# Hybrid attention, expert FFN and convolution block: order of the convolution's fill and drain, zeroing of the second FFN's rows, and products of ones in TensorE's waits

### What does this kernel compute?

```python
x = x + attention(layernorm(x))      # linear attention, 16 heads, x is (2, 2048, 128) f32
x = x + ffn(layernorm(x))            # FFN 1
x = x + convolution(layernorm(x))    # dynamic 31-tap convolution over the running mean
x = x + ffn(layernorm(x))            # FFN 2, the same weights

def ffn(x):                          # T = 4096 tokens, 8 experts, 2 choices a token
    logits = layernorm(x) @ router_w.T
    top_v, top_i = top_k(logits, 2)
    pos = cumsum(onehot(top_i)) - 1             # rank of the token among its expert's hits
    slot = expert * 1280 + pos                  # 1280 rows an expert, later hits dropped
    buf = zeros(8 * 1280 + 1, 128); buf[slot] = x[tokens]
    h = silu(g) * u                             # g, u = split(buf @ w12.T)
    y = h @ w3.T
    out[tokens] += y[slot] * weight
```

### What does the change do?

- Attention: for the two groups after which `keys` runs, the ranks (`count`) are computed between the query and key products.
- The eight zero fills of `slots[1]` are issued after the first row loads of FFN 1. The first row load of each FFN is split, and its first chunk has a semaphore of its own. w12 and w3 have separate semaphores.
- Fill: z's moments and rows of group 1 come after the subtractions and exponentials of group 0; the taps of group 0 are loaded after all sends of FFN 1.
- Drain: the last group's projection has its own bank, group 6's `choose`, `count` and `place` move behind group 7's `divide`, and GpSimd splits the weights of FFN 2 one turn earlier.
- `stir(n)` issues n products of ones, 128x128 by 128x512 in bf16, into a bank that nothing reads, in TensorE's waits.

```diff
@@ sync
+                eng.dma_start(xb[0][:, 0:CH, :], slots_v[r][0][:, 0:CH, :]).then_inc(s["first_rows"], 16)
+                eng.dma_start(xb[0][:, CH:CT, :], slots_v[r][0][:, CH:CT, :]).then_inc(xb_loaded[0], 16)
+                load_rows(0, 1, r)
+                if r == 0:
+                    for e in range(E):
+                        eng.dma_start(slots_v[1][e], unused).then_inc(s["zero_late"], 16)
...
-                        load_weights(i + 1, b)
+                        load_w12(i + 1, b)
                         load_rows(i + 1, b, r)
+                        load_w3(i + 1, b)
...
             x_again(0)
             store_means(0, 0)
+            for n in range(2):
+                eng.wait_ge(sent[n], sent_by(E // 2, 0))
+            x_again(1)
             eng.wait_ge(s["consts_pool"], 5)
             load_taps(0, 0)
@@ gpsimd, drain
-                if old:
-                    scatter(*row(g - 2), 1, range(0, 3 if g == NG else 4 if late else 8))
+                if old and g != NG:
+                    scatter(*row(g - 2), 1, range(0, 4 if late else 8))
...
                 if g == NG:
-                    scatter(*row(g - 2), 1, range(3, 6))
+                    scatter(*row(g - 2), 1, range(0, 3))
...
                 if g == NG:
-                    scatter(*row(g - 2), 1, range(6, 8))
-                    split_weights(0, 0, 1)
+                    scatter(*row(g - 2), 1, range(3, 8))
...
+                if g == NG - 1:
+                    eng.wait_ge(s["prod_ready"], eighth(*row(g - 1), 7))
+                    for b in range(2):
+                        split_weights(0, b, 1)
@@ scalar, fill
-                z_rows(*row(1))
                 exp(*row(0), 1)
                 exp(*row(0), GT - 2)
                 exp(*row(0), GT - 1)
+                z_rows(*row(1))
@@ vector
                 if late:
                     divide(*row(g - 1))
+                if g == NG:
+                    choose(chain, *row(g - 2), 1)
...
                     v_moments(chain, *row(g - 1))
+                if g == NG:
+                    place(chain, *row(g - 2), 1)
...
+                if g < 0:
+                    eng.wait_ge(x_back[g + 2], 16)
+                    moments(chain, "z", at_x(g + 2), 1.0, LN_EPS)
@@ tensor
+                if between is not None:
+                    count(*row(between), 0)
...
+            def stir(n):
+                for _ in range(n):
+                    eng.matmul(bank[3][:, :], ones[:, 0:P], share[:, :], start=True, stop=True)
+
+            def stir_while_scattering(r):
+                i, q = B - 1, GPB - 1
+                for n in range(GT * TOPK):
+                    eng.wait_ge(s["last_scatters"], GT * TOPK * r + n + 1)
+                    stir(5)
+                eng.wait_ge(scattered[q % 2], rows_moved(i, q, r))
+                stir(8)
...
+                if not n and g > GPB - 2:
+                    stir(4)
                 router(*row(g), 0)
...
-                    keys(1, n)
+                    keys(1, n, between=g)
                     add_kv(1, n - 1)
-                count(*row(g), 0)
+                else:
+                    stir(4 if g + 2 in ALL else 7)
+                    count(*row(g), 0)
+                if not n and g + 1 in ALL:
+                    stir(6)
...
+            stir_while_scattering(0)
             experts(0)
...
+            def stir_while_routing(i, q):
+                stir(4)
+                for name, r in (("var_v", 0), ("rstd_v", 0), ("v_normed", 0), ("x_convolved", 0), ("var_r", 1), ("rstd_r", 1)):
+                    eng.wait_ge(s[name], grp(i, q, r))
+                    stir(5)
```

More of the change, by code:

```diff
@@ L224, in hybrid_block @@
             "var_r", "rstd_r", "xf_ready", "xf_copied", "ids_ready", "xfT_ready", "xfT_copied", "logits_ready",
-            "hits_ready", "gap_ready", "gap_risen", "gap_exp", "pos_ready", "routed",
-            "w_high", "w_split", "xbT_ready", "xbT_copied", "xbT_high", "xbT_low", "g_ready", "u_ready", "silu_ready", "hid_ready",
+            "last_scatters", "hits_ready", "gap_ready", "gap_risen", "gap_exp", "pos_ready", "routed",
+            "first_rows", "w_high", "w_split", "xbT_ready", "xbT_copied", "xbT_high", "xbT_low", "g_ready", "u_ready", "silu_ready", "hid_ready",
             "y_ready", "y_copied", "ids_copied",
@@ L239, in hybrid_block @@
         x_back = [sem(f"x_back{n}") for n in range(NG)]
-        w_loaded = [sem(f"w_loaded{n}") for n in range(2)]
+        w12_loaded = [sem(f"w12_loaded{n}") for n in range(2)]
+        w3_loaded = [sem(f"w3_loaded{n}") for n in range(2)]
         xb_loaded = [sem(f"xb_loaded{n}") for n in range(2)]
@@ L327, in att_sets, with v_bank @@
             return 2 if i == B - 1 and q else 1
+        def v_bank(i, q):
+            return bank[0 if (i, q) == (B - 1, GPB - 1) else 6]
         def row(g):
@@ L349, in _, with load_w12, load_w3 @@
         def _(eng):
-            for m in (w_loaded, xb_loaded, ci_stored, taps_loaded):
+            for m in (w12_loaded, w3_loaded, xb_loaded, ci_stored, taps_loaded):
                 for n in range(2):
[L352 to L356, removed]
+                    eng.sem_inc(m[n], 16 * SEED * {id(taps_loaded): 8}.get(id(m), 1))
+            def load_w12(i, b):
+                eng.dma_start(w12_sb[b][:, :], w12T[bass.ds(i * 2 + b, 1)].squeeze(0)).then_inc(w12_loaded[b], 16)
+            def load_w3(i, b):
+                eng.dma_start(w3_sb[b][:, :, :], w3T[bass.ds(i * 2 + b, 1)].squeeze(0)).then_inc(w3_loaded[b], 16)
             rt = NT // B
@@ L374, in _ @@
             for b in range(2):
-                load_weights(0, b)
-            for e in range(E):
-                eng.dma_start(slots_v[1][e], unused).then_inc(s["zero_late"], 16)
+                load_w12(0, b)
+                load_w3(0, b)
             for dst, src in ((wpe_sb, wpe), (wfc_sb, wfcT), (gammaB_sb, gammaB), (betaB_sb, betaB)):
@@ L389, in expert_io @@
                     eng.wait_ge(scattered[n], rows_moved(B - 1, GPB - 2 + n, r))
-                for b in range(2):
-                    load_rows(0, b, r)
+                eng.dma_start(xb[0][:, 0:CH, :], slots_v[r][0][:, 0:CH, :]).then_inc(s["first_rows"], 16)
[4 more added lines that the diff above has]
+                        eng.dma_start(slots_v[1][e], unused).then_inc(s["zero_late"], 16)
                 with eng.Fori(0, E // 2 - 1) as i:
@@ L433, in _ @@
             store_means(0, 0)
+            for n in range(2):
+                eng.wait_ge(sent[n], sent_by(E // 2, 0))
+            x_again(1)
             eng.wait_ge(s["consts_pool"], 5)
             load_taps(0, 0)
-            for n in range(2):
-                eng.wait_ge(sent[n], sent_by(E // 2, 0))
-            for g in range(1, NG):
+            for g in range(2, NG):
                 x_again(g)
@@ L545, in scatter @@
                         bounds_check=SLOTS - 1, oob_is_err=False).then_inc(scattered[p], 16)
+                    if (i, q) == (B - 1, GPB - 1):
+                        eng.sem_inc(s["last_scatters"], 1)
             def number_rows(i, q, r):
@@ L582, in ids @@
             def ids(b, i, r):
+                if isinstance(i, int) and i == 0:
+                    eng.wait_ge(s["first_rows"], 16 * (r + 1))
                 wait_alone(eng, xb_loaded[b], by_pair(i, r, 1))
@@ L598, in send_runs @@
                         eng.wait_ge(s["y_copied"], nth(i, EARLY.index((b, c)), 0))
[L599 to L603, removed]
                         for t in range(CH * c, CH * (c + 1)):
@@ L608, in send_runs @@
                             landed[b] += 16
+                eng.wait_ge(s["zero_late"], 16 * E)
+                for m in range(2):
+                    ins = eng.memset(taps[m][:, :, GN + 2:GN + 3], 0.0)
+                ins.then_inc(s["consts_pool"], 1)
             def split_and_send(i, r, first=False, last=False):
@@ L614, in split_and_send @@
                     return
-                if not (first and r == 0):
+                if not first:
                     split_weights(i, 1, r)
@@ L630, in split_weights @@
                 wait_alone(eng, s["y_ready"], chunk(i, b, NC - 1, r) - 2 * NC)
-                wait_alone(eng, w_loaded[b], by_pair(i, r, 2))
+                wait_alone(eng, w12_loaded[b], by_pair(i, r, 1))
                 eng.tensor_copy(w12_parts[b][0][:, :], w12_sb[b][:, :]).then_inc(s["w_high"], 1)
@@ L655, in _ @@
             settle(B - 1, 0)
-            eng.wait_ge(s["zero_late"], 16 * E)
             experts(0)
@@ L855, in v_rows @@
                 eng.wait_ge(s["rstd_v"], grp(i, q))
-                normed("v", v_hat, lambda j: bank[6][:, C * j:C * (j + 1)], "v_normed")
+                normed("v", v_hat, lambda j: v_bank(i, q)[:, C * j:C * (j + 1)], "v_normed")
             def route_rows(i, q):
@@ L1256, in v_moments @@
                 eng.wait_ge(s["v_out"], grp(i, q))
-                moments(chain, "v", lambda j: bank[6][:, C * j:C * (j + 1)], 1.0, CONV_EPS)
```

(29 more changed lines are left out.)

### What does the profiler show before the change?

The page is one execution under the profiler, slowest core; times in us unless marked ns, Lnnn a source line. Parts: engine busy times, 40 slices in busy tenths (PEclk is TensorE's granted clock), DMA queues, the critical chain, the costliest instruction groups (busy, mean ns, idle before and its releaser), DMA issues. The chain is left out here.

```text
span 956.4 us, 15661 instructions
## 1 busy us (share of the span) xinstructions
PE 774.4 (81%) x5232; PEld 595.4 (62%) x5232; DVE 603.5 (63%) x1470; ACT 318.4 (33%) x728; POOL 558.5 (58%) x471
## 2 busy tenths in 40 slices
PE   4878782498999999677888988888551899999995
PEld 3656561498999999433334333343221799999995
DVE  5476656459555545368999999999861345555442
ACT  2323112243444344223334234234122344434441
POOL 5045777167777776411354753744566367878875
PEclk9978555699999999869998988989775899999998
DMA  9997121223444443741425325145011234444432
GB/s 189 195 199 145 62 64 59 70 50 50 80 85 84 87 80 35 148 109 29 102 87 122 78 68 122 53 89 125 23 39 31 61 71 84 84 85 84 81 29 24
DMA packets 103377, 80.39 MB, mean 84 GB/s; under 512 B 16400, under 2 KB 86800, under 8 KB 103312
## 3 DMA queue, kind: packets, MB, share of 16 engines
q1 hardware_dynamic: 76176, 62.61, 28.8%
q0 software_dynamic: 27136, 16.96, 13.2%
HBM read 45.63 MB, written 35.98 MB: 85 GB/s over the span
## 5 line engine op out<-in xcount | busy, mean ns | idle before, releaser
L1465 PE MATMUL bank<-xbT_hi,w_lo 128*128 128x256 f32 x640 | 195.8, 306 | 8.5 <-DVE xbT_lo L1108 8.3
L542 POOL DMA_INDIRECT slots<-choice,scatter_at x128 | 152.5, 1192 | 72.2 <-issue 42.7
L1467 PE MATMUL bank<-xbT_hi,w_hi 128*128 128x256 f32 x640 | 182.3, 285 | 0.0
L1466 PE MATMUL bank<-xbT_lo,w_hi 128*128 128x256 f32 x640 | 182.2, 285 | 0.0
L1116 DVE TENSOR_TENSOR hid<-silu_g,bank 128x512 f32<-128x512 f32 x160 | 109.8, 686 | 88.5 <-PE bank L1467 76.8
L751 ACT ACTIVATE silu_g<-bank 128x512 f32<-128x512 f32 x160 | 94.2, 589 | 200.0 <-PE bank L1467 199.9
L1490 PE MATMUL bank<-w_sb,hid 128*128 128x128 f32 x1280 | 155.6, 275 | 0.0
L578 POOL DMA_INDIRECT out<-yb,send_at x80 | 125.0, 1563 | 51.2 <-DVE yb L1126 26.4
L1490 PEld LDWEIGHTS bank<-w_sb,hid 128*128 128x128 f32 x1280 | 149.9, 192 | 0.0
L1240 DVE TENSOR_TENSOR arena_w<-taps,arena 128x2048 f32<-128x2048 f32 x64 | 145.5, 2281 | 5.5 <-ACT arena L835 3.9
L1465 PEld LDWEIGHTS bank<-xbT_hi,w_lo 128*128 128x128 f32 x640 | 123.7, 193 | 11.2 <-DVE xbT_lo L1108 5.9
(11 more groups left out here) (182 smaller groups left out, 1199.3 us busy)
## 6 DMA issues: line engine op xcount, KB each, us to landing
taps<-ci_pad SPq DMA_DIRECT2D x56, 257.5 KB, 5.8
slots<-arena_w SPq DMA_DIRECT2D x16, 650.0 KB, 14.6
xb<-slots SPq DMA_DIRECT2D x16, 650.0 KB, 6.3
w_sb<-w12T SPq DMA_DIRECT2D x16, 512.0 KB, 3.8
w_sb<-w3T SPq DMA_DIRECT2D x16, 256.0 KB, 4.3
taps<-ci_pad SPq DMA_DIRECT2D x8, 257.0 KB, 9.0
slots<-choice,scatter_at POOLq DMA_INDIRECT x128, 2.5
resid<-X SPq DMA_DIRECT2D x8, 256.0 KB, 2.4
```

Of the source, the lines that this page charges most:

```text
L542: eng.indirect_dma_start(slots[r], bass.IndirectOffsetOnAxis(scatter_at[p][:, n:n + 1], 0), (xf, xf_twin)[n % TOPK][p][:, n // TOPK, :], None,
L1465: eng.matmul(to, ws[1], xs[0], start=True, stop=False)
L1466: eng.matmul(to, ws[0], xs[1], start=False, stop=False)
L1467: return eng.matmul(to, ws[0], xs[0], start=False, stop=True)
```

### How fast was the old version?

| stretch of the span, us | what runs | TensorE busy | VectorE busy | GpSimd busy | granted clock |
|---|---|---|---|---|---|
| 50 to 100 | attention, first scatters | 38.93 | 35.24 | 27.50 | 0.80 |
| 100 to 150 | attention, routing, scatters | 37.85 | 30.33 | 37.62 | 0.53 |
| 150 to 200 | last scatters, FFN 1 begins at 178 | 23.47 | 25.39 | 23.31 | 0.64 |
| 240 to 300 | FFN 1 experts | 59.28 | 31.05 | 45.89 | 1.00 |
| 400 to 420 | fill of the convolution | 8.52 | 10.49 | 3.76 | 0.57 |
| 500 to 600 | convolution | 86.32 | 95.54 | 52.67 | 0.88 |
| 700 to 720 | drain | 6.45 | 10.06 | 10.87 | 0.71 |
| 720 to 740 | drain, last scatters | 3.19 | 2.84 | 12.72 | 0.50 |
| 740 to 760 | FFN 2 begins at 744 | 14.24 | 5.97 | 5.09 | 0.77 |
| 800 to 900 | FFN 2 experts | 99.51 | 50.48 | 78.75 | 1.00 |

### What was expected?

Expert stages were taken as bound by TensorE, the three passages between stages by chains of waits. Gains of 7.5, 5 and 6.5 us sum to 19, less 2 for zero writes and ones: 941 us, range 932 to 952.

### What happened to the run time?

The kernel now needs 2.6% less time.

The changed kernel takes 932.86 us, the median of four runs (930.63 to 935.12). The kernel before took 956.92 us beside it, in four runs (954.99 to 960.59). The ratio is 0.9744, with a 95% interval of 0.9703 to 0.9786: faster by 2.6%. The profiled execution has a span of 932.4 us against 956.4 us.

The account below looks back on a forecast made before the run.

Parts of the forecast that it names:

- three passages between stages: Into FFN 1, fill and drain: chains of waits set the time there; gains of 7.5, 5 and 6.5 us.
- The expert stages keep their length.: Both FFNs: bound by TensorE, busy nearly throughout at the full clock, so their length does not change.
- The way into FFN 1: Passage from routing to FFN 1's first products: earlier last scatter, split row load and warmer clock save 7.5 us together.
- Earlier ranks and a warm clock in the routing: Attention stage: ranks counted earlier in two groups and a warmer clock bring the last scatter forward by about 4 us.
- The split load: Way into FFN 1: TensorE's 18.52 us wait ends with a row load; loading the first chunk alone saves 1.5 us.
- a warm clock at the first products: Start of FFN 1: first products start 0.21 us apart, later about 0.12; products of ones ahead save about 2 us.
- The fill: Start of the convolution: VectorE idles 9.18 us for reloaded X; doing the ready subtractions first saves 5 us.
- when the taps land: Fill: with subtractions done first, products can begin once the taps land, near 407 instead of 414.83.
- The drain and the way into FFN 2: Convolution's end to FFN 2: scatters move by about 4 us, split load and warm clock give 2.5; together 6.5 us.
- The order: Drain: without group 6's choice and placing ahead of group 7's projection, the moments come some 2.5 us earlier.
- Load and clock: Way into FFN 2: the split load and the warm clock give 2.5 us more.
- The strongest way to the other side: First experts: 5 MB of zeros delay weights, TensorE stalls some 15 us, ones delay routing, gains halve: 965 us; slower 0.04.

### Why was the prediction right, and where its terms were off?

The forecast was 941 us, in a range of 932 to 952. The median of 932.86 us lies 0.86 us inside its fast edge, and two of the four runs lie outside (931.58 and 930.63), so the hit of the range owes something to luck. Direction and mechanism (three passages between stages, bound by chains of waits) were right. The gain was 24.1 us, and 17 us had been forecast from 958.07.

**The main cause** of the measured gain is that the routed rows are sent, landed and loaded earlier. Of the 24.0 us between the profiled spans, 16.2 lie in the two passages that end with their arrival: 10.9 up to the first products of FFN 1, and 5.3 from the drain's start to the first products of FFN 2. Another 2.8 lie in the fill, and 7.1 in the two expert stages; the convolution's steady part and the end took 2.1 us more.

With one part at a time put back into the changed kernel, the gain over the kernel before shrank as follows, each with some 4 to 5 us of uncertainty: by 7.8 us with the old loads of rows and weights, by 7.0 us with the ranks counted behind keys and values, by 6.5 us without the products of ones, by 4.8 us with the old fill (taps loaded ahead of the last sends, moments ahead of the subtractions), by 3.1 us with the old drain (group 6's choice, ranks and places ahead of group 7's projection), and by 0.6 us, which is nothing, with the zero fills back in the attention stage. By the time alone the last two can't be told from the changed kernel, and the fill hardly; the stage lengths show 4.1 us for the fill and 1.9 us for the drain. No single part carries the gain. The six add up to 29.8 us, more than the whole. This need not mean that parts gain only together, as the median of the changed kernel, uncertain by some 4 us, stands in all six.

- **"The expert stages keep their length."** This was wrong and is the step that failed. They became 4.2 and 2.9 us shorter. GpSimd splits w12 into high and low parts, but it waited for w12 and w3 on one semaphore, and the next rows were loaded behind both. With w3 waited for again, w3 ahead of the rows, and the first load whole, FFN 1 took 202.7 us instead of 200.7, TensorE again waited 2.0 us for rows at one change of expert, and GpSimd waited 5.1 us in all for w3. The two separate semaphores stood in the diff and had no term in the sum. Another part of the 4.2 and 2.9 us is the clock at the entries, which the forecast had counted with the ways in. FFN 1 began with 5.7 us at 1.2 GHz before and 3.6 us after; FFN 2 with 3.3 us before and none after. Three kernels in which FFN 1 began at the full clock took 199.2 to 199.4 us for it, and three in which it began at 1.2 GHz for 3 to 4 us took 200.5 to 200.8, so such a stretch costs about 1.4 us. By this, an estimate, the clock is 1 us of the 4.2 and 1.4 us of the 2.9. About 1 us of FFN 1 stays open.
- **The way into FFN 1, forecast 7.5 us, was 10.9 us up to the first products.** Earlier ranks and a warm clock in the routing had been given 4 us. The last scatter came 8.5 us earlier. With the ranks of the first two groups counted late again, the first scatter came 3.4 us later and the third group waited 3.88 us for its ranks: 6.9 us between this kernel and the changed one, in the second half together with a clock at 1.2 GHz and ones ahead of a count that began 1.7 us late. The term saw only the waits that had a name in the profile (1.42 us in one group), and missed that GpSimd is bound by scatters from its first one on, so that whatever brings that one forward counts in full. The first scatter came 5.5 us earlier in all; what is not the ranks is in part variation and in part open. The split load was given 1.5 us; the way from last scatter to first low part shrank by 2.4 us. The 2 us for a warm clock at the first products did not come in full: about 1 us, as said above. The ones can't be shown to have brought it, as the kernel without them had only 3.2 us at 1.2 GHz there.
- **The fill, forecast 5 us, was 2.8 us.** The idle 9.18 us ahead of the moments was in part not a matter of VectorE's order. The sends of FFN 1 landed late because the tap load shared the DMA engines with them: with the old fill put back, X was loaded again 7.2 us after the last send was issued (7.4 in the kernel before), and 2.8 us after it in the changed kernel. The estimate that products begin "when the taps land" took the taps' landing from the old place. Behind the sends they are issued 7.3 us later, counted from the last hidden tile, and VectorE, ready earlier, waits 8.32 us for them, until 13 us after their issue.
- **The drain and the way into FFN 2, forecast 6.5 us, was 5.3 us.** The forecast had 4 us for the drain, and it was 2.7. The order gave 1.9 us instead of 2.5, for `place` now stands in the next link of the chain. The ones gave 1.2 us, close to the 1 us forecast. Load and clock were given 2.5 us; the way in shrank by 2.5 us through the load alone (with the old loads it was 2.4 us longer again), and the clock's 1.4 us came on top, in the length of FFN 2.
- **2 us were taken off for the zero fills' new place and for ones ahead of real products.** No cost of the fills is seen: they were issued within 24.9 us in a stretch of over 30 us without other loads. The sends beside them landed in 8.2 us instead of 3.3, and no stage became longer by it. The strongest way to the other side, a stall of 15 us in FFN 1, did not occur.

The clock's part agrees with the Trainium skill, TensorE: Matmul & The Clock Gate, section "What's actually happening", which says that the slow state is the default and that activity releases it: in the attention stage the granted clock was 0.84 from 100 to 150 us with the ones, and 0.53 without.

### What carries over to other kernels?

Where one engine works back to back from some moment on (here GpSimd with 64 scatters), look at what starts it and count every microsecond there in full, even if the profile names no wait behind it. Give each loaded operand a semaphore of its own, and order loads by who needs them first (here the two were worth some 2 us together in an expert stage); a joint wait hides the cost in an engine that seems to have slack. A transfer issued early "because it is ready" can hold back the one that everybody waits for: with the tap load ahead of the last sends, these landed 4.4 us later. Then ask who waits for the transfer that was moved back: here the first `product` waits 8.32 us for the taps, and whether the move pays by itself was not measured.

### What had not been expected of the hardware

- The very first indirect scatter begins 3.3 to 3.5 us after its indices are written, in six of the eight kernels (4.2 us with the zero fills early, 5.4 us before the change), while later ones that wait for their indices begin about 0.8 us after. What takes the difference was not found.
- The clock did not behave alike at entries that look alike. In the changed kernel TensorE stood 0.39 and 1.62 us between the ones and the first products of FFN 1, and 0.40 and 1.56 us in FFN 2. The first entry ran at 1.2 GHz for about 3.6 us, the second kept 2.4 GHz. With the same ones, FFN 1 began at the full clock in three of six kernels (zero fills early, old fill, old ranks) and at 1.2 GHz in the other three. So ones ahead of a stage are no guarantee, at half clock they can delay real work (one count began 1.7 us late), and their effect has to be read from the start times of the stage's first products.
- Indirect DMAs of GpSimd land later beside large writes that SyncE issues: 8.2 us (median of eight sends) beside the zero fills, and 3.3 us where the fills had been done earlier, with nothing else changed.
